# Input tiles ahead of weights and tables, interleaved row moments, and moved steps between two batches, in an attention and expert layer

**Profile.** How to read it: one execution, slowest core, us unless ns; L and a number is a source line. 1 busy time by engine, 2 the same in 40 slices (tenths; PEclk the granted TensorE clock), 3 DMA queues, 4 the chain that set the end, 5 groups by cost and what they waited for, 6 DMA issues and landing times.

```text
span 1916.5 us, 29294 instructions; the slowest of 8 cores (1897.1 to 1916.5 us)
## 1 busy us (share of the span) xinstructions
PE 1831.2 (96%) x9458; PEld 774.2 (40%) x9458; DVE 879.4 (46%) x1538; ACT 931.4 (49%) x1624; POOL 193.8 (10%) x187
## 2 busy tenths in 40 slices
PE   3799999999999999997899999999999999999999
PEld 2443344444444444443444434444444444444444
DVE  4477534433444434454614873433444434444343
ACT  4322355656656565654520223656656655656500
POOL 1066300000000000000002661000000000000000
PEclk9899999999999999999999999999999999999999
DMA  9333521311236132113283445111111642121163
GB/s 212 106 83 83 139 70 23 65 36 34 45 86 157 34 49 50 37 34 79 79 261 121 94 109 140 23 23 34 35 23 34 161 93 32 25 34 23 34 183 136
DMA packets 91151, 149.58 MB, mean 78 GB/s; under 512 B 45056, under 2 KB 45312, under 8 KB 84352
## 3 DMA queue, kind: packets, MB, share of 16 engines
q1 hardware_dynamic: 83232, 96.98, 17.6%
q0 software_dynamic: 7776, 50.74, 15.5%
HBM read 156.07 MB, written 25.30 MB: 95 GB/s over the span
## 4 chain that ended last, share of the span: by engine, by line
PE 86%; DMA 5%; DVE 3%; SPq 3%; issue 2%; POOL 1%; ACT 0%; DVEq 0%; POOLq 0%; ACTq 0%
PE P L347 51%; PE P L426 8%; PE P L370 8%; PE P L390 6%; PE P L392 6%; PE P L299 5%; DMA s_qo<-x 2%; DMA s_kT<-s_R 1%; DMA s_RS<-s_Z 1%; SPq L950 1%; PE P L342 1%; DVE s_R L550 1%; SPq L890 1%; DVE s_Z L562 1%; PE P L322 1%
## 5 line engine op out<-in xcount | busy, mean ns | idle before, releaser
L347 PE MATMUL P<-s_w,s_xnT 128*128 128x512 bf16 x4096 | 998.9, 381 | 9.2 <-DVE s_R L550 9.0
L803 ACT ACTIVATE s_Z<-P,s_negm 128x512 bf16<-128x512 f32 (+3 forms) x1280 | 692.5, 624 | 496.3 <-PE P L370 490.6
L550 DVE SCALAR_TENSOR_TENSOR s_R<-P,s_wcol,s_R 128x512 f32<-128x512 f32 x512 | 383.6, 750 | 560.3 <-PE P L347 557.4
L347 PEld LDWEIGHTS P<-s_w,s_xnT 128*128 128x128 bf16 x4096 | 371.0, 98 | 516.2 <-issue 143.6
L426 PE MATMUL P<-s_xnT,s_w 128*128 128x512 bf16 x1024 | 228.7, 381 | 7.9 <-DVE s_R L633 7.0
L390 PE MATMUL P<-s_Z,s_vh 128*65 128x512 bf16 (+3 forms) x640 | 218.6, 347 | 0.0
L392 PE MATMUL P<-s_Z,s_vh 128*128 128x512 bf16 (+3 forms) x640 | 215.2, 347 | 0.0
L370 PE MATMUL P<-s_qo,s_kT 64*128 64x512 bf16 (+3 forms) x1280 | 173.2, 349 | 2.0 <-DVE s_aug L689 2.0
L825 POOL DMA_DIRECT2D s_w<-wex x36 | 19.2, 533 | 1380.1 <-PE P L347 1337.9
L426 PEld LDWEIGHTS P<-s_xnT,s_w 128*128 128x128 bf16 x1024 | 97.8, 98 | 136.6 <-issue 25.3
L783 ACT ACTIVATE s_XS<-s_R 128x1024 bf16<-128x1024 bf16 x32 | 33.8, 1057 | 239.8 <-POOL s_R L856 239.8
(11 more groups left out here) (83 smaller groups left out, 812.9 us busy)
## 6 DMA issues: line engine op xcount, KB each, us to landing
s_w<-wex POOLq DMA_DIRECT2D x36, 1024.0 KB, 9.4
s_R<-x SPq DMA_DIRECT2D x64, 256.0 KB, 5.7
s_kT<-x SPq DMA_DIRECT2D x20, 512.0 KB, 7.5
s_w<-wqk POOLq DMA_DIRECT2D x8, 1024.0 KB, 12.4
s_kT<-s_R SPq DMA_DIRECT2D x128, 64.0 KB, 2.0
s_qo<-s_R SPq DMA_DIRECT2D x128, 64.0 KB, 2.0
s_Z<-rec SPq DMA_DIRECT2D x32, 256.0 KB, 4.3
part<-s_R SPq DMA_DIRECT2D x32, 256.0 KB, 5.1
```

The source lines that it names most:

```text
L347: mm = t.matmul(bank[:, 0:512], src[:, fc * L + tt * 128: fc * L + (tt + 1) * 128], wsl[:, fc * 512:(fc + 1) * 512], start=(fc == 0 and e ...
L550: v.scalar_tensor_tensor(a, bank[:, 0:512], wcol[:, tt * 8 + e: tt * 8 + e + 1], a, op0=ALU.mult, op1=ALU.add).then_inc(s_ac, 1)
L803: a = sc.activation(pt(m, kp, h)[:, off:512], P[2 + kp * 2 + h][:, off:512], AF.Exp, bias=negm[:, c:c + 1])
```

**Starting point.**

| | before |
|---|---|
| median of 3 runs | 1918.36 us (1917.6 to 1924.67) |
| profiled execution: time, span of its slowest core (3) | 1918.07 us, 1916.5 us |
| spans of the 8 cores | 1897.1 to 1916.5 us |
| TensorE busy over the span | 1831.2 us (96%) |
| 0 to 80 us: TensorE, VectorE, ScalarE busy | 37.5, 39.6, 37.8 us |
| 0 to 20, 20 to 40, 40 to 60, 60 to 80 us: share of the DMA engines | 0.89, 1.02, 0.94, 0.22 |
| the x tile at the end of the chain of the first 82 us | landed at 62.7 us |
| 880 to 920 us (between the batches): TensorE busy | 23.8 us |
| the same, 880 to 900 and 900 to 920 us: granted clock | 0.90, 0.76 |

**Computes.**

```python
xn = _layernorm(x, axis=-1)                       # x: (16, 2048, 1024) f32
# attention: 16 heads of 64, rotary embedding on q and k, causal mask
q = apply_rope(xn @ Wq.T + bq) * scale
k = apply_rope(xn @ Wk.T + bk)
v = xn @ Wv.T + bv
attn = softmax(where(causal, q @ k.T, -100000.0))
a = (attn @ v) @ Wo.T + bo
# experts: 8 of 1024x1024, gate = softmax(xn @ gate_w + gate_b), kept where >= 0.1, renormalised
f = sum(weights[:, e:e+1] * (xn @ expert_w[e] + expert_b[e]) for e in range(8))
return x + a + f
```

**Modification.** In batch 0 all 16 x tiles are put on SyncE's queue ahead of the tables, and GpSimd's weight loads wait for x tiles that have landed or have been normalised. VectorE interleaves the moments of tile k+2 with those of tile k+1, and the values of a tile follow its transposes by five tiles instead of four. In the rotary stage, two of the four product buffers become double, and ScalarE scales the tables in four slices, each after its last use for k. Between the batches, the first "wo" step moves from step 6 to step 9, `scale_out` from step 4 to step 7, and the load of batch 1's first value weights waits for the last reciprocals. In batch 1's tail the two steps are moved by one.

```diff
-LAG_V = 4
+LAG_V = 5
 LAG_T = 2
-LAG_W = 6
+LAG_W = 9
...
-        if k == lag - 1 and s == 0:
+        if k == 5 and s == 0:
             out.append(("bv", 1, 0, 0))
...
-    tb = [R1[:, 4096 + i * 512: 4608 + i * 512] for i in range(4)]
+    tc = [R1[:, 4096 + i * 512: 4608 + i * 512] for i in range(4)]
...
+    ta = [(tc[0], tc[1]), (XTf[:, 0:512], XTf[:, 512:1024])]
...
-                if tt == 3:
+                if tt == 4:
                     stats(s * 16 + 15)
-                if tt == 10:
+                if tt == 11:
                     t.wait_ge(s_dg, s + 1)
...
             if s == 0:
-                moments(0, 0)
-                moments(0, 1)
-                for k in range(NT + LAG_V + 1):
-                    if k < NT:
-                        shift(0, k)
-                    if k + 2 < NT:
-                        moments(0, k + 2)
+                for k in range(-2, NT + LAG_V + 1):
+                    i, j = k + 2, k + 1
+                    if i < NT:
+                        v.wait_ge(s_x[i], 16)
+                        if i >= 2:
+                            v.wait_ge(s_ag, i - 1)
+                        stats_of(0, i, 0)
+                    if 0 <= j < NT:
+                        mean_of(0, j)
+                    if i < NT:
+                        stats_of(0, i, 1).then_inc(s_bn, 1)
+                    if 0 <= j < NT:
+                        add_eps(0, j)
                     if k > LAG_V:
                         v_out(0, 0, k - LAG_V - 1)
+                    if 0 <= j < NT:
+                        invert(0, j)
+                    if 0 <= k < NT:
+                        shift(0, k)
...
-                if tq == 1:
-                    v.wait_ge(s_t4, item_no(s, 1, 0, 0))
-                    v.tensor_scalar(R1[:, 0:4096], R1[:, 0:4096], scl[:, :], None,
-                                    op0=ALU.mult).then_inc(s_scl, 1)
-                    v.wait_ge(s_scl, s + 1)
...
-                        if it > 0:
-                            v.wait_ge(s_re, it)
-                        v.scalar_tensor_tensor(tb[0], E[:, 0:512], bE, Ct[:, wsl],
+                        if tq == 1 and qd == 0:
+                            v.wait_ge(s_scl, s * NWIN + win + 1)
+                        if it == s * 32:
+                            v.wait_ge(s_tp, NT * (s + 1))
+                        if it > 1:
+                            v.wait_ge(s_re, it - 1)
+                        v.scalar_tensor_tensor(ta[it % 2][0], E[:, 0:512], bE, Ct[:, wsl],
                                                op0=ALU.add, op1=ALU.mult).then_inc(s_t1, 1)
...
                 if kind == "moe":
                     evict(s, icol, e, tt)
-                    if tt == (2 if s == 0 else 4):
+                    if tt == (2 if s == 0 else 5):
                         recip(s, NP - 1)
-                    if tt == (4 if s == 0 else 10):
+                    if tt == (7 if s == 0 else 11):
                         scale_out(s, NP - 1)
...
+        def scale_tables(s, win):
+            sc.wait_ge(s_cf, 16 * 4)
+            sc.wait_ge(s_t4, item_no(s, 0, NQ - 1, win) + 1)
+            both = R1[:, 0:4096].rearrange("p (a l) -> p a l", a=2)[:, :, win * 512:(win + 1) * 512]
+            sc.activation(both, both, AI, scale=scl[:, 0:1]).then_inc(s_scl, 1)
...
+            for h in range(s * 16, s * 16 + 15):
+                square(h)
+                if h % 16 in (6, 7):
+                    scale_tables(s, h % 2 * 2)
+                    scale_tables(s, h % 2 * 2 + 1)
             for tt in range(NT):
                 v_out(s, 1, tt)
-                if tt == 6:
+                if tt == 1:
+                    square(s * 16 + 15)
+                if tt == 7:
                     sc.wait_ge(s_m4, s + 1)
...
         g.dma_start(out=idb[:, :], in_=idn_d).then_inc(s_id, 16)
+        g.wait_ge(s_x[2], 16)
         load_v(0)
         g.dma_start(out=gws[:, :], in_=gw_d).then_inc(s_gw, 16)
         g.memset(vh[:, 64::VW], 1.0).then_inc(s_ms, 1)
+
+        g.wait_ge(s_xn, 9)
         load(0, wqk_d[0])
+        g.wait_ge(s_xn, 13)
         for dst, src in ((tri, tri_d), (e32, e32_d), (bvz, bvz_d), (ebx, ebx_d)):
...
             if s == 0:
-                g.wait_ge(s_av, win_no(s, NP - 1, NWIN - 1) + 1)
+                g.wait_ge(s_rb, 32 * NP)
                 load_v(0)
...
         for tt in range(NT):
             x_load(0, tt)
-            if tt == 11:
-                tables()
-                for dst, src in ((bqk, bqk_d), (gbt, gb_d), (eye, eye_d), (scl, scl_d)):
-                    y.dma_start(out=dst[:, :], in_=src).then_inc(s_cf, 16)
+        for dst, src in ((bqk, bqk_d), (gbt, gb_d), (eye, eye_d), (scl, scl_d)):
+            y.dma_start(out=dst[:, :], in_=src).then_inc(s_cf, 16)
+        tables()
         y.wait_ge(s_xn, NT)
```

More of the change, by code:

```diff
@@ L495, in vector_program, with stats_of, mean_of, add_eps @@
     def vector_program(v):
+        def stats_of(s, tt, half):
+            o = (tt % 2) * 12 + half * 6
+            return v.bn_stats(st12[:, o:o + 6], x_tile(s, tt)[:, half * 512:(half + 1) * 512])
+        def mean_of(s, tt):
+            o = (tt % 2) * 12
+            v.wait_ge(s_bn, s * NT + tt + 1)
+            v.bn_aggr(mvar[:, tt * 2:tt * 2 + 2], st12[:, o:o + 12]).then_inc(s_ag, 1)
+        def add_eps(s, tt):
+            v.wait_ge(s_ag, s * NT + tt + 1)
+            v.tensor_scalar(lr1[:, tt:tt + 1], mvar[:, tt * 2 + 1:tt * 2 + 2], 1e-5, None,
+                            op0=ALU.add).then_inc(s_ep, 1)
+        def invert(s, tt):
+            v.wait_ge(s_ep, s * NT + tt + 1)
+            v.reciprocal(lr2[:, tt:tt + 1], lr1[:, tt:tt + 1]).then_inc(s_va, 1)
         def moments(s, tt):
-            n = s * NT + tt
-            xs = x_tile(s, tt)
-            b = tt % 2
             v.wait_ge(s_x[tt], 16 * (s + 1))
@@ L504, in moments @@
                 v.wait_ge(s_xn, NT * s)
[L505 to L513, removed]
+            stats_of(s, tt, 0)
+            stats_of(s, tt, 1).then_inc(s_bn, 1)
+            mean_of(s, tt)
+            add_eps(s, tt)
+            invert(s, tt)
         def shift(s, tt):
@@ L621, in vector_program @@
                         v.wait_ge(s_pe, it + 1)
-                        if it > 0:
-                            v.wait_ge(s_re, it)
-                        v.scalar_tensor_tensor(tb[0], E[:, 0:512], bE, Ct[:, wsl],
+                        if tq == 1 and qd == 0:
[5 more added lines that the diff above has]
+                        v.scalar_tensor_tensor(ta[it % 2][0], E[:, 0:512], bE, Ct[:, wsl],
                                                op0=ALU.add, op1=ALU.mult).then_inc(s_t1, 1)
                         v.wait_ge(s_po, it + 1)
-                        v.scalar_tensor_tensor(tb[1], O[:, 0:512], bO, St[:, wsl],
+                        v.scalar_tensor_tensor(ta[it % 2][1], O[:, 0:512], bO, St[:, wsl],
                                                op0=ALU.add, op1=ALU.mult).then_inc(s_t2, 1)
@@ L630, in vector_program @@
                             v.wait_ge(s_ro, it)
-                        v.scalar_tensor_tensor(tb[2], E[:, 0:512], bE, St[:, wsl],
+                        v.scalar_tensor_tensor(tc[2], E[:, 0:512], bE, St[:, wsl],
                                                op0=ALU.add, op1=ALU.mult).then_inc(s_t3, 1)
-                        v.scalar_tensor_tensor(tb[3], O[:, 0:512], bO, Ct[:, wsl],
+                        v.scalar_tensor_tensor(tc[3], O[:, 0:512], bO, Ct[:, wsl],
                                                op0=ALU.add, op1=ALU.mult).then_inc(s_t4, 1)
@@ L651, in vector_program @@
             v.wait_ge(s_gl, s + 1)
+            v.wait_ge(s_re, 32 * (s + 1))
             l3 = lg.rearrange("p (t e) -> p t e", e=8)
@@ L759, in v_out, with square @@
                           AI).then_inc(s_ve, 1)
+        def scale_tables(s, win):
[3 more added lines that the diff above has]
+            sc.activation(both, both, AI, scale=scl[:, 0:1]).then_inc(s_scl, 1)
+        def square(h):
+            o = (h % 2) * 2048
+            sc.wait_ge(s_ro, 2 * h + 2)
+            if h >= 2:
+                sc.wait_ge(s_sp, h - 1)
+            sc.activation(sqb[:, o:o + 1024], stg[:, o:o + 1024], AF.Square)
+            sc.activation(sqb[:, o + 1024:o + 2048], stg[:, o + 1024:o + 2048],
+                          AF.Square).then_inc(s_sq, 1)
         def out_rows(s, dc, win):
@@ L777, in scalar_program @@
                         spread(0, k - 1)
[L778 to L785, removed]
+            for h in range(s * 16, s * 16 + 15):
[3 more added lines that the diff above has]
+                    scale_tables(s, h % 2 * 2 + 1)
             for tt in range(NT):
                 v_out(s, 1, tt)
-                if tt == 6:
+                if tt == 1:
+                    square(s * 16 + 15)
+                if tt == 7:
                     sc.wait_ge(s_m4, s + 1)
                     sc.activation(stp[:, :], stp[:, :], AF.Sqrt).then_inc(s_rt, 1)
-                if tt == 8:
```

(5 more changed lines are left out.)

**Estimate beforehand.** TensorE was taken to be the bound nearly everywhere, so only its idle time could be won: 16 (start) + 4 (k and q projections) + 7 (between batches) = 27 us, 1918 - 27 = 1891 us, between 1877 and 1907.

**Effect.** Change in run time: -0.25%.

The changed kernel takes 1915.36 us (median), the ratio to the kernel before is 0.9975 with a 95% interval of 0.9965 to 0.9986: some 5 us faster, where 27 us were forecast. The profiled execution has a span of 1910.5 us on its slowest core (core 4; 1904.1 to 1910.5 us over the eight).

A forecast was written before the change was run, and what follows sets the result against it.

The forecast's parts named there:

- 16 us at the start of batch 0: Start of batch 0: earlier x tiles cut TensorE's wait for normalised tiles; 16 us off, not the whole 22 us.
- 4 us in the k and q projections: Rotary stage: double buffers and scaling by ScalarE remove some 3 us of TensorE's hold-up in batch 0, 1 us in batch 1.
- 7 us between the batches: Between batches: holding back the weight load and scaling three steps later end VectorE's stall; 7 us off TensorE's 16 idle us.
- What bounds the start: Start of batch 0: TensorE waits 42.5 us for normalised tiles because x shares the DMA engines with weights and tables.
- The last x tile was to land near 40 us: Start of batch 0: by DMA prices, x alone takes 26 us, about 33 us with first value weights; last tile near 40.
- some 3 us a tile as the new limit: Start of batch 0: estimated from busy totals plus hand-overs, over 16 tiles from about 8 us, five value groups behind.
- The strongest way to the other side: Held-back projection weights and constants land late, later "wo" steps merely move idle time: 1916 us; no separate chance given.
- The stall of VectorE behind the three DMAs: Between batches: VectorE's scaling of the last head pair waits for DMAs of 13.49, 5.35 and 4.67 us; should go.
- The first DMA was to fall by 9 us or more: Between batches: with the weight load held back, the 13.49 us DMA should fall by 9 us or more.
- VectorE's moments would then limit the steps: Between batches: once the scaling stall goes, VectorE's moments set the pace of the steps; 7 us taken off.

**Why the prediction was wrong.**

The forecast was 1891 us (1877 to 1907), 27 us faster: 16 us at the start of batch 0, 4 us in the k and q projections, 7 us between the batches. The changed kernel took 1915.4 us, a ratio of 0.9975. The main cause is one statement's place. In the first stage each tile is normalised and transposed, and TensorE then forms its values in a group of eight matmuls, which VectorE copies out. The change puts that copy ahead of the reciprocal and the shift that a later tile's normalising waits for, so that values group, copy, reciprocal, root, normalising and transposes wait for each other in one ring, 6.2 to 7.1 us a tile. The k projection began at 107.4 us instead of 88.6. With the copy alone moved behind the two, it began at 73.8 us and the kernel took 1883.9 us (ratio 0.981); with the copy alone one step later, at 67.4 us and 1877.6 us (ratio 0.9768).

- **What bounds the start: right.** The prediction said that TensorE's 42.5 us of waiting there came from x sharing the DMA engines with weights and tables. The new order of loads alone moved the k projection from 88.6 to 67.8 us and the kernel by a ratio of 0.99, some 19 us, a little more than the 16 forecast. VectorE's wait for x fell from 27.7 to 8.9 us in the changed kernel as well. The last x tile was to land near 40 us; from 45 to 48 us the share of the DMA engines was 0.00, so it had come by then. The 16 us don't follow from the forecast's own terms: 8 us, 16 tiles of 3 us and five values groups of 1.9 us end near 66 us, 23 us before the 88.6.
- **The step that failed: some 3 us a tile as the new limit.** That pace came from each engine's busy time over the stage, 37 to 40 us, plus hand-overs, as if the engines would work side by side whatever the order of their statements. The changed kernel took 6.2 to 7.1 us a tile. Some 3 us is the pace of a loop in which the engines can overlap: the order of before on VectorE, with the copy last in its step, ran at 2.8 us a tile with x early, and the changed kernel with the copy one step later at 2.5 us. With the copy where the change puts it, no engine on this path works beside another. VectorE's wait for values groups rose from 11.9 to 54.8 us. The prediction named the interleaving nowhere among its terms. It was in the diff: a copy that waits for TensorE, placed ahead of two small instructions that TensorE's next step waits for. The Trainium skill says in "Perfetto Trace Analysis", section "Tensor Engine Instruction (MATMUL, LD_WEIGHTS)", that VectorE and ScalarE are strict FIFO. The trace agrees: VectorE stood idle for 3.96 us before the copy at 45.03 us, and the reciprocal behind it, whose input was ready by then, began only as the copy ended, at 45.63 us.
- **The later values didn't help.** Five tiles of lag instead of four on TensorE look like more room, but VectorE's copy moved by the same count, and its place in the step took away the tile of slack that the old place, at the end of the step, had. Nor did the interleaved moments help: with x early, the projection began at 67.8 us with the order and lag of before and at 67.4 us with the new ones and the copy one step later.
- **The low clock is a consequence that added to the loss.** TensorE's granted clock was 0.57 from 40 to 60 us, most of it at the lower of the two levels (1.2 of 2.4 GHz), while the engine stood idle for 7.6 of 20 us, 2 to 3 us in each turn. A values group then took up to 3.62 us instead of 1.89, the transposes 1.01 instead of 0.61. By these durations a turn of the ring of 7.05 us would be an estimated 4.9 us at the full clock, and the one turn that ran at the faster pace, from 66.27 to 71.23 us, took 4.96 us: twice the 2.5 us reached. So of the 4.6 us that a slow turn loses, about 2.5 are the order and 2.1 the clock. With the copy moved behind the two statements the clock of the stretch was 1.00, with nothing else changed. The Trainium skill's page "TensorE: Matmul & The Clock Gate", section "What's actually happening", says that the throttled state is the default and that activity releases it. The trace agrees as far as it goes: TensorE was busy for 12.4 of the 20 us at 0.57, and for 19.8 of 20 us at 1.00 with the copy one step later.
- **The strongest way to the other side had the time and not the cause.** It gave 1916 us, by held-back projection weights that land late and by idle time merely moved between the batches; that 1915.4 us came out is chance. TensorE's waits up to 240 us name no load, and the stretch between the batches got shorter by 12.0 us. Putting the old loads back into the changed kernel delayed the k projection from 107.4 to 116.3 us, and holding them back in the kernel before sped it up: the held-back loads are sound.
- **The k and q projections: 4 us forecast, 2.4 us found** (1.3 in batch 0, 1.1 in batch 1). TensorE's wait for the rotary products fell from 5.5 to 4.1 us in batch 0. There the gain is hardly clear of the scatter: the four kernels with these parts took 121.1 to 122.2 us in the stretch, the four without 122.1 to 122.9. In batch 1 it is clear: 119.2 to 119.5 against 120.3 to 121.0. No run took the buffers and ScalarE's scaling apart.
- **Between the batches: the mechanism right, the size too small.** The stall of VectorE behind the three DMAs (row sums out, reciprocals out and back) did go: its waits for them fell from 12.3 to 1.1 us, and the stretch fell by 12.0 us, not 7. The first DMA was to fall by 9 us or more; it fell by 6.3, from 13.49 to 7.18 us. In the kernel before these changes alone gave a ratio of 0.9926, and the later weight load alone 0.9955, with the row sums landing in 7.06 us instead of 13.49. The forecast took 7 of TensorE's 16 idle us because VectorE's moments would then limit the steps. They do, with mostly 2.9 us a step on the chain of waits from 902 to 926 us, but TensorE was idle for only 5.3 us of the 40 there.
- **Not forecast at all: 6.6 us in the second half of the values** (35.9 to 31.8 us, and 34.4 to 31.9). Before, TensorE waited 2.3 us in each batch for ScalarE's copy, which stood behind the last squares; the change puts those squares behind two copies, and that wait is gone. In batch 0 the granted clock was also 0.83 from 220 to 230 us before, and 1.00 in the changed kernel throughout that stretch (228 to 261 us). The four kernels with the change took 31.8 us in batch 0, the four without 34.3 to 35.9. That this move is the cause is argued from the waits, and no run had it alone.

The stretches add up to about 2 us of gain on the median core; the measured 5 us are those of the slowest core (1916.5 and 1910.5 us in the two profiled executions).

**What to carry to other kernels.**

Before summing busy times for a stage that several engines share, write down for each engine which statement waits for whom, and follow one tile round: a wait that returns to its own engine within one step makes the times add instead of overlap. An instruction that waits for a far engine belongs behind the small ones that others wait for, or one step later; a copy of 0.7 us put ahead of a reciprocal and a shift cost here some 32 us (ratios of 0.9975 and 0.981 to the same kernel before). When a change has parts in several stages, cut both traces at the same events on each core before looking for a cause: a total of 0.25% hid a loss of 19 us and gains of about 21.

**What was not expected of the hardware.**

A transfer of 2 KB of row sums, issued at 884.0 us behind two 1 MB weight loads of another queue (881.6 and 882.1 us), took 13.49 us to land; with the second of the two loads issued later, and nothing else changed, it took 7.06 us. A ring of waits between engines cost TensorE twice: the idle time itself, 2.4 us in each turn, and the lower clock (0.57 from 40 to 60 us), by which the same eight matmuls took 3.62 us in place of 1.89.
